# Attention softmax: subtractions spread over five steps, exponentials one step later

**Profile.** How to read it: one execution, slowest core, us unless ns; L and a number is a source line. 1 busy time by engine, 2 the same in 40 slices (tenths; PEclk the granted TensorE clock), 3 DMA queues, 4 the chain that set the end, 5 groups by cost and what they waited for, 6 DMA issues and landing times. The chain is left out here.

```text
span 3333.6 us, 48569 instructions; the slowest of 8 cores (3282.3 to 3333.6 us)
## 1 busy us (share of the span) xinstructions
PE 2595.1 (78%) x16869; PEld 1560.3 (47%) x16869; DVE 1631.1 (49%) x2242; ACT 1005.6 (30%) x1355; POOL 1095.3 (33%) x1043
## 2 busy tenths in 40 slices
PE   3999999058889898988603240799989999999996
PEld 2455555034545454544302210655655665665662
DVE  4666665745666666667535632124323323323334
ACT  1455555024444444343201100322221221221220
POOL 1111110114676666667312221322332232232221
PEclk9999999579999999999755565899999999999998
DMA  7877774634546464645498600753554454455440
GB/s 171 232 212 208 227 213 130 85 102 139 149 130 154 124 155 134 152 136 133 89 209 239 182 38 18 246 183 142 170 201 161 165 197 171 165 192 171 160 168 13
DMA packets 145132, 522.31 MB, mean 157 GB/s; under 512 B 20762, under 2 KB 21530, under 8 KB 124412
## 3 DMA queue, kind: packets, MB, share of 16 engines
q0 software_dynamic: 54272, 274.05, 30.4%
q1 hardware_dynamic: 90620, 245.15, 24.3%
HBM read 492.93 MB, written 118.59 MB: 183 GB/s over the span
## 5 line engine op out<-in xcount | busy, mean ns | idle before, releaser
L1801 PE MATMUL ps_w<-tT_s,ring_w 128*128 128x256 bf16 x4864 | 556.6, 278 | 60.3 <-DMA ring_w<-w1b,idxW_s 55.8
L1801 PEld LDWEIGHTS ps_w<-tT_s,ring_w 128*128 128x128 bf16 x4864 | 481.2, 100 | 138.1 <-issue 74.9
L1776 ACT ACTIVATE hT_s<-ps_w,b1j_s 128x256 bf16<-128x256 f32 x608 | 287.5, 473 | 851.2 <-PE ps_w L1801 844.0
L1815 PE MATMUL ps_o<-woS_s,hT_s 128*128 128x512 bf16 x2432 | 531.3, 379 | 0.0
L893 PE MATMUL ps_s<-A_bf_s,xlT_s 128*128 128x400 bf16 x2048 | 394.9, 350 | 86.8 <-ACT S_s L846 82.6
L357 PE MATMUL ps_sc<-G_bf_s,xT_s 128*128 128x408 bf16 x2048 | 399.3, 338 | 3.5 <-ACT xT_s L293 3.5
L783 PE MATMUL ps_x<-P_s,xl_s 128*128 128x401 bf16 x2048 | 376.7, 337 | 15.7 <-DVE acc_s L967 10.0
L1815 PEld LDWEIGHTS ps_o<-woS_s,hT_s 128*128 128x128 bf16 x2432 | 235.7, 98 | 286.5 <-issue 8.5
L893 PEld LDWEIGHTS ps_s<-A_bf_s,xlT_s 128*128 128x128 bf16 x2048 | 206.2, 102 | 258.8 <-issue 134.4
L928 DVE TENSOR_TENSOR gmax_s<-gmax_s,S_s 128x800 f32<-128x800 f32 x127 | 164.4, 1295 | 273.2 <-ACT S_s L846 224.8
L824 POOL TENSOR_TENSOR acc_s<-acc_s,sB_s 128x802 f32<-128x802 f32 x120 | 261.8, 2181 | 101.9 <-DVE acc_s L967 94.8
(11 more groups left out here) (288 smaller groups left out, 2564.5 us busy)
## 6 DMA issues: line engine op xcount, KB each, us to landing
x_in<-x SPq DMA_DIRECT2D x128, 512.0 KB, 5.9
xi_s<-x SPq DMA_DIRECT2D x128, 512.0 KB, 4.8
xlnT<-xT_s SPq DMA_DIRECT2D x128, 256.0 KB, 2.9
w1b<-w1p POOLq DMA_DIRECT2D x32, 1024.0 KB, 11.3
xlT_s<-xlnT SPq DMA_DIRECT2D x128, 256.0 KB, 4.0
y1x<-y1x_s SPq DMA_DIRECT2D x32, 514.0 KB, 9.6
xq_in<-xq SPq DMA_DIRECT2D x32, 512.0 KB, 6.7
woS_s<-wof POOLq DMA_DIRECT2D x4, 2048.0 KB, 66.3
```

The source lines that it names most:

```text
L1776: e.activation(hT[j % 2][:, f, :], ps_w[n % 3][:, 0:BLK], AF.Gelu, bias=b1j[j % 2][:, f:f+1]).then_inc(m_gl, 1)
L1801: mm = e.matmul(ps_w[n % 3][:, 0:BLK], ring[c % RING][:, k, (f%4)*128:(f%4+1)*128], tT[j % 2][:, k, :], start=(k == 0), stop=(k == 7))
L1815: e.matmul(ps_o[tt][:, hf*512:(hf+1)*512], hT[j % 2][:, f, tt*128:(tt+1)*128], woS[:, f, hf*512:(hf+1)*512], start=(f == 0), stop=False)
```

**Starting point.**

| what | value |
|---|---|
| median of 3 runs | 3347.58 us (3343.28 to 3375.92) |
| the profiled execution | 3335.11 us |
| its span on the slowest core, core 0 | 3333.6 us |
| spans of the 8 cores | 3282.3 to 3333.6 us |
| busy: TensorE / VectorE / ScalarE / GpSimd | 78% / 49% / 30% / 33% |
| score matmuls (line 893) | first at 722.5 us, last at 1543.8 us |

**Computes.**

```python
scores = jnp.einsum('bhld,bhud->bhlu', Q, K_samp) * scale
M = scores.max(-1) - scores.mean(-1)
_, top_idx = jax.lax.top_k(M, u)
Q_top = jnp.take_along_axis(Q, top_idx[..., None], axis=2)
attn = jax.nn.softmax(jnp.einsum('bhud,bhld->bhul', Q_top, K) * scale, axis=-1)
ctx_top = jnp.einsum('bhul,bhld->bhud', attn, V)
```

**Modification.**

`TURN[i]` lists the tiles of the group before that VectorE subtracts in step i: one in step 2, two in each of steps 3, 4 and 5, and one in step 6, where it was two in each of steps 2 to 5. ScalarE takes exponentials by `TURN[i-1]`: in step i those of the tiles that VectorE subtracts in step i-1.

```diff
+    TURN = [(), (), (0,), (1, 2), (3, 4), (5, 6), (7,), ()]
...
                         copy_scores(GT * g + i)
                     if g >= 2 and i == 2:
                         scale(g - 1)
-                    if g >= 1 and 2 <= i < 6:
-                        weights(GT * (g - 1) + 2 * (i - 2))
-                        weights(GT * (g - 1) + 2 * (i - 2) + 1)
+                    if g >= 1:
+                        for n in TURN[i-1] if i else ():
+                            weights(GT * (g - 1) + n)
                     if g >= 1:
                         normalise(GT * (g - 1) + i)
...
                         new_maximum(g - 1)
-                    if g >= 1 and 2 <= i < 6:
-                        subtract(GT * (g - 1) + 2 * (i - 2))
-                        subtract(GT * (g - 1) + 2 * (i - 2) + 1)
+                    if g >= 1:
+                        for n in TURN[i]:
+                            subtract(GT * (g - 1) + n)
```

**Predicted.** TensorE should bound nearly every score-and-sum step; 7.5 us a group over 14 groups gives 104 us, less 15 to 20 us, about 87 us saved: 3260 us, 8 times in 10 between 3235 and 3300 us.

**Effect.** Change in run time: -3.2%.

The kernel after takes 3246.93 us (median of 10 runs), the one before 3353.97 us in the same comparison; the ratio is 0.9678, 95% interval 0.963 to 0.9726. That is 92 to 124 us less, 108 in the middle. The profiled execution took 3245.12 us, its slowest core, core 6, 3243.6 us. (Some executions of every kernel here fall into a disturbed state that lengthens them by several per cent; they are left out of the ratios but not of the medians, so a median can stand high beside its ratio.)

A forecast was written before the change was run, and what follows sets the result against it.

The forecast's parts named there:

- Its way to a slower kernel: Score-and-sum stage: subtractions not ready even one step later, copies still wait, five 8.2 us steps; 3382 us, chance 0.03.
- This term: Score-and-sum groups: 5.8 us TensorE idle plus 1.66 us slow matmuls, together 7.5 us, over 14 groups 104 us saved.
- the deduction of 15 to 20 us: Taken off the 104 us for VectorE subtractions stretched beside GpSimd and the untouched group start; about 87 us remain.
- The prediction's VectorE step of 5.3 us: Score-and-sum step after the change: VectorE's own work, about 1.98 + 3.30 us, against a mean TensorE step of 5.9 us.

**Why the prediction was right, and where it was mis-sized.**

The prediction was 3260 us, 87 us less than before, with a range of 3235 to 3300; measured were 3246.93 us and a ratio of 0.9678 (0.963 to 0.9726), 108 us less.

**The main cause.** In the kernel before, ScalarE took the exponentials of a step behind that step's copy of the scores and ahead of the next copy. They need VectorE's subtractions, which stand behind the maximum of the copy just made. So copy, maximum, accumulation, two subtractions, exponential, normalisation and the next copy made a closed loop of 8.2 to 9.5 us in four of eight steps, where TensorE needs 5.46. The change puts the next copy ahead of these exponentials, and the loop is open. With it, score matmuls wait 2.7 us for copies in the whole stage, where they had waited 82.6. Shown by doing it alone: with the subtractions left in pairs in steps 2 to 5 and only the exponentials one step later, behind the copy, the kernel took 3238.21 us, ratio 0.9619 (0.9556 to 0.9682), no worse than the whole change. Spreading the subtractions over five steps without the delay made it slower, ratio 1.0098 (1.0049 to 1.0147).

**It is the place behind the copy that counts, not the later step.** With the exponentials one step later but ahead of the copy, the kernel took 3345.58 us, ratio 0.9959 (0.9916 to 1.0002). The prediction had said that what counts is the exponentials going behind the next copy, and that holds. Its way to a slower kernel was that the subtractions might not be ready even one step later, and the copies would still wait for them. The first half came: in the kernel after, exponentials waited 64 us for subtractions, 61 times. The second didn't: these waits lay behind a copy already made, and the next copies waited 298 us for TensorE and for no subtraction. With the exponentials ahead of the copy, where they do, the stage took 804.1 us, against 720.6 with them behind it and 821.6 before.

**The size.** The prediction added 5.8 us of TensorE idle time and 1.66 us of slow matmuls in a group, 7.5 us, over 14 groups 104 us. A group fell from 54.64 to 47.40 us, 7.24 us, over 14 groups 101 us, and the stage by 101.0 us. This term was right to 3 us. Its parts are there too, on core 0: the waits of score matmuls for copies fell from 82.6 to 2.7 us, and the same matmuls took 369.4 us in place of 394.9.

**The step that was mis-sized** is the deduction of 15 to 20 us for VectorE's stretched subtractions and the start of a group. Nothing of it showed: in the new group TensorE is busy for 46.91 of 47.40 us, and the stage gained the whole 101 us. The prediction's VectorE step of 5.3 us was off too; with GpSimd beside it a step takes 7.1 us, longer than TensorE's 5.46. It cost TensorE nothing: only three steps of eight have two subtractions, and VectorE is busy for 38 of 47 us in a group; with four such steps in a row, in the kernel with the delay alone, TensorE didn't wait either. What is late there delays an exponential and what ScalarE has behind it, the normalisation and the next copy, but by less than these may be late. The rest of the 108 us lies within the interval of the ratio.

**What the prediction didn't see** is how near the result lies to a second gate. The first sums of a group need ScalarE's last normalisation, which can be about 3 us late before TensorE waits, where a copy can be about 6.9 us late (both are estimates from the rows of the kernel after). In the kernel after, that normalisation ended 0.14 us before the sums started, in the group looked at. With the exponentials ahead of the copy and the subtractions spread, TensorE waited 62.2 us there; with the subtractions in pairs, which leaves ScalarE's step 7 free, 4.4 us, and the scores took 775 us where they had taken 804 (the two ran on different chips, and the intervals of their ratios overlap; the shift of the waits doesn't hang on that). So the spread made the kernel before slower, went with the longer stage in this pair too, and in no kernel gained anything that can be measured.

**What to carry to other kernels.**

When an engine works its list in order, look for the instruction that waits for another engine's answer to work of the same step: everything behind it, also what needs no answer, is paced by the round trip. Put what the busiest engine needs next (here the copy that frees a score bank) ahead of it, and take the answer a step later; this costs no instruction. Then find each place where the busiest engine waits for that list and how late it may be there, since they differ (6.9 and about 3 us here), and work moved later eats the smallest of these first.

**What the runs showed of the hardware.**

VectorE and GpSimd hold each other up, by about a whole instruction at most. Minimum, median and maximum in ns of VectorE's maximum, subtraction and accumulation from PSUM and of GpSimd's two updates, in the kernel after, core 6:

```profile
L932 DVE TENSOR_TENSOR gmax_s<-gmax_s,S_s x127: 976/993/2683, 741.1 to 1455.6; 128x800 f32<-128x800 f32 x127
L961 DVE TENSOR_TENSOR S_s<-S_s,mB_s x128: 977/1594/2678, 770.2 to 1491.0; 128x800 f32<-128x800 f32 x128
L971 DVE TENSOR_TENSOR acc_s<-acc_s,ps_x x112: 975/978/992, 846.1 to 1492.4; 128x802 f32<-128x802 f32 x112
L828 POOL TENSOR_TENSOR acc_s<-acc_s,sB_s x120: 1595/2352/2653, 811.6 to 1504.0; 128x802 f32<-128x802 f32 x120
L836 POOL TENSOR_TENSOR accP_s<-accP_s,P_s x127: 1595/2268/2467, 776.1 to 1505.6; 128x802 f32<-128x802 f32 x127
```

The two with both inputs in SBUF take 0.98 us or up to 2.68, about one GpSimd update (1.60 us) more; the one with an input in PSUM takes 0.98 us every time. GpSimd's take 1.60 us or up to 2.65, about one VectorE instruction more. The Trainium skill, page "SBUF — State Buffer", section "Who interferes with whom", says that a VectorE instruction with two SBUF inputs contends with a GpSimd instruction that reads SBUF, and that one with at most one SBUF input outside the two-port modes doesn't; the trace agrees, with 2.68 against 0.99 us at most.

After idle stretches of some 2.5 to 4 us TensorE mostly, but not always, ran at half pace for a while. In the kernel before, a score tile that followed 3.84 us of idle time took 4.53 us in place of 2.87; the stretch of those matmuls has a granted clock of 0.62, and the next score tile, after a wait of 0.90 us, 1.00. In the kernel with the exponentials ahead of the copy, 3.94 us idle were followed by 5.31 us at 0.50, the 1.2 of the two levels 1.2 and 2.4 GHz. The columns are the length, then the busy time (and instructions) of PE, PEld, DVE, ACT and POOL, the granted TensorE clock, the DMA share and GB/s; before, core 0:

```profile
1430.97:1435.30 4.33, 4.33 (x17) 2.04 (x17) 4.30 (x4) 0.87 (x1) 2.27 (x2) 0.62 0.60 182
1439.17:1442.04 2.87, 2.87 (x16) 1.46 (x16) 2.49 (x3) 2.84 (x3) 0.46 (x1) 1.00 0.90 307
```

Exponentials ahead of the copy, core 6:

```profile
1329.57:1334.88 5.31, 5.31 (x16) 2.42 (x17) 2.07 (x2) 1.71 (x2) 3.42 (x3) 0.50 0.68 210
```

So one wait of 3.9 us cost 2.6 us more (5.52 for 2.92), where waits of 0.9 and 1.3 us cost nothing more. The length of the wait alone doesn't settle it. Two waits in one group of the kernel before, core 0:

```profile
1102.89 2.87 PE L893 MATMUL ps_s<-A_bf_s,xlT_s 128*128 128x400 bf16 x16 [3.84 <-ACT S_s L846]
...
1111.09 4.55 PE L893 MATMUL ps_s<-A_bf_s,xlT_s 128*128 128x400 bf16 x16 [2.58 <-ACT S_s L846]
```

Here 3.84 us idle cost nothing more, at a granted clock of 1.00, and 2.58 us cost 1.7 us more, at 0.61. The Trainium skill, page "TensorE: Matmul & The Clock Gate", section "What's actually happening", names the same two levels, 1.2 GHz after idleness and 2.4 GHz after activity; the trace agrees, with 0.50 and 1.00.
